# Ternary feed-forward: squares in the first weights' memory, rounding without the wait for the second weights, later key and value casts

**Trace summary.** How to read it: one execution, slowest core, us unless ns; L and a number is a source line. 1 busy time by engine, 2 the same in 40 slices (tenths; PEclk the granted TensorE clock), 3 DMA queues, 4 the chain that set the end, 5 groups by cost and what they waited for, 6 DMA issues and landing times.

```text
span 1425.4 us, 22656 instructions
## 1 busy us (share of the span) xinstructions
PE 1303.2 (91%) x7052; PEld 672.7 (47%) x7052; DVE 1044.3 (73%) x1984; ACT 704.3 (49%) x1715; POOL 725.2 (51%) x742
## 2 busy tenths in 40 slices
PE   6997999999999866888799999979999999999988
PEld 3553444444444334356554454535555445445454
DVE  5556798888989786688866343378887877887864
ACT  4223444454444344687686443455555545555432
POOL 2334676676765555533343331256656665755540
PEclk9999999999999978699999999999999999999999
DMA  7000766756565623000004000055776675675740
GB/s 282 30 30 21 149 136 160 152 136 155 133 161 126 147 108 119 1 1 0 1 1 148 30 30 1 0 117 135 160 168 138 155 175 133 151 171 122 176 100 30
DMA packets 380178, 149.36 MB, mean 105 GB/s; under 512 B 352281, under 2 KB 353945, under 8 KB 379602
## 3 DMA queue, kind: packets, MB, share of 16 engines
q1 hardware_dynamic: 378626, 147.96, 42.9%
q10 hardware_dynamic: 1488, 0.59, 0.2%
HBM read 63.58 MB, written 1.05 MB: 45 GB/s over the span
## 4 chain that ended last, share of the span: by engine, by line
PE 72%; DVE 12%; issue 7%; ACT 4%; POOL 4%; DMA 2%; SPq 0%; DVEq 0%; ACTq 0%; POOLq 0%
PE PS L678 14%; PE PS L679 14%; PE PS L680 14%; PE PS L899 10%; PE PS L914 7%; DVE arena L1963 3%; PE PS L920 3%; DVE arena L1947 2%; PE PS L863 2%; PE PS L731 1%; POOL arena L1584 1%; PE PS L1066 1%; PE PS L851 1%; DMA arena<-x_wv 1%; PE PS L954 1%
## 5 line engine op out<-in xcount | busy, mean ns | idle before, releaser
L678 PE MATMUL PS<-arena 128*128 128x512 f16 (+5 forms) x1164 | 428.5, 370 | 27.4 <-ACT arena L1329 7.9
L679 PE MATMUL PS<-arena 128*128 128x512 f16 (+5 forms) x1164 | 428.8, 370 | 0.0
L680 PE MATMUL PS<-arena 128*128 128x512 f16 (+5 forms) x1164 | 428.0, 369 | 0.0
L1584 POOL TENSOR_SCALAR arena<-arena 128x512 f16<-128x512 f32 (+1 forms) x256 | 279.0, 1090 | 172.6 <-DVE arena L1956 169.4
L1963 DVE SCALAR_TENSOR_TENSOR arena<-arena 128x512 f16<-128x512 f32 (+1 forms) x256 | 272.8, 1066 | 13.8 <-POOL arena L1584 13.0
L1507 POOL TENSOR_TENSOR arena<-arena 128x512 f16<-128x512 f32 (+5 forms) x176 | 213.8, 1226 | 86.2 <-ACT arena L1222 36.6
L1329 ACT ACTIVATE arena<-PS,arena 128x768 f32<-128x768 f32 (+1 forms) x192 | 159.1, 828 | 168.1 <-DVE arena L1947 104.0
L899 PE MATMUL PS<-arena 128*128 128x512 f16 x960 | 237.0, 379 | 2.9 <-DMA arena<-arena 2.9
L1947 DVE TENSOR_REDUCE arena<-PS 128x1 f32<-128x768 f32 (+1 forms) x192 | 165.1, 860 | 46.5 <-PE PS L680 45.6
L678 PEld LDWEIGHTS PS<-arena 128*128 128x128 f16 (+2 forms) x1164 | 116.3, 100 | 160.4 <-issue 27.4
L680 PEld LDWEIGHTS PS<-arena 128*128 128x128 f16 (+2 forms) x1164 | 116.1, 100 | 124.3 <-issue 7.6
(11 more groups left out here) (202 smaller groups left out, 1744.6 us busy)
## 6 DMA issues: line engine op xcount, KB each, us to landing
arena<-x_wq SPq DMA_DIRECT2D x16, 1024.0 KB, 6.1
arena<-x_wo SPq DMA_DIRECT2D x16, 1024.0 KB, 6.3
arena<-arena SPq DMA_TRANSPOSE x256, 3.2
arena<-f_down SPq DMA_DIRECT2D x1, 4096.0 KB, 13.9
arena<-f_up SPq DMA_DIRECT2D x1, 4096.0 KB, 14.0
arena<-ctx SPq DMA_DIRECT2D x2, 1024.0 KB, 12.0
arena<-x_wk SPq DMA_DIRECT2D x2, 1024.0 KB, 9.7
arena<-x_wv SPq DMA_DIRECT2D x2, 1024.0 KB, 14.9
```

The lines of the kernel that those rows point to most:

```text
L678: pe.matmul(ps, lh, rh, start=first, stop=False)
L679: pe.matmul(ps, lh, rl, start=False, stop=False)
L680: return pe.matmul(ps, ll, rh, start=False, stop=last)
L1584: pool.tensor_scalar(m.split[:, h, 0, :], s.prob[:, prob_ring(a, k), :], inv[:, k % 4:k % 4 + 1], 1.0, ALU.mult, ALU.mult).then_inc(s.prob ...
```

**Starting point.**

- median of 3 executions: 1429.86 us (1429.4 to 1429.93)
- profiled execution, its own time: 1427.24 us
- span of that profile: 1425.4 us
- mean granted TensorE clock: 0.968
- TensorE matmul busy: 1303.2 us, 91%
- VectorE, ScalarE, GpSimd busy: 1044.3, 704.3, 725.2 us
- chain of waits: last turns of the second weights, end: 752.6 us
- chain of waits: transposes of the second rounded tile, start: 756.33 us
- chain of waits: second product, first tile (16 matmuls): 758.22 us, takes 5.03 us
- chain of waits: second product, second tile: 764.14 us, takes 3.45 us
- chain of waits: second product ends, projection begins: 775.39 us
- chain of waits: first key transposes of the projection: 783.16 us

**Reference program.**

```python
# layer 2, feed-forward: w_up (2048, 512), w_down (512, 2048)
def _act_quant(x):
    amax = jnp.clip(jnp.max(jnp.abs(x), axis=-1, keepdims=True), EPS, None)
    s = 127.0 / amax
    return jnp.clip(jnp.round(x * s), -128.0, 127.0) / s
def _weight_quant(w):
    wc = jnp.clip(w, -1.0, 1.0)
    scale = jnp.mean(jnp.abs(wc)) + EPS
    return jnp.clip(jnp.round(wc / scale), -1.0, 1.0) * scale
def _bitlinear(x, w):
    return jnp.einsum('bsi,oi->bso', _act_quant(x), _weight_quant(w))
h = jnp.square(jax.nn.relu(_bitlinear(x, w_up)))
return _bitlinear(h, w_down)

# layer 3, attention: keys and values of context and latents
kv = jnp.concatenate([context, latents], axis=1)
k = (kv @ Wk).reshape(bsz, kv_len, KV_HEADS, HEAD_DIM)
v = (kv @ Wv).reshape(bsz, kv_len, KV_HEADS, HEAD_DIM)
k = rms_norm(k, k_norm_w)
```

**Modification.** The squares are written into a new view, `squared`, of the memory of `up` instead of back into `hid`, and GpSimd no longer waits for the row maximum before it squares a tile. Both rounding operations read `squared`, and the second no longer waits for the last turn of the second weights. Since `wkv` lies on the same memory as `squared`, ScalarE's casts of the key weights stand behind the sixth copy of `hidT` instead of the fourth, and those of the value weights behind the eighth instead of the sixth.

```diff
         hid = r.take("hid", [P, NT, FF], F32)
+        squared = up.rearrange("p a b -> p (a b)").rearrange("p (t f) -> p t f", t=NT)
         hidQ = upQ.rearrange("p a b -> p (a b)").rearrange("p (t f) -> p t f", t=NT)
...
-                if n in (3, 5):
-                    act_kv_weights(act, M3, (n // 2 - 1,))
+                if n in (5, 7):
+                    act_kv_weights(act, M3, (n // 2 - 2,))
...
                 pool.wait_ge(f2_relu, 4 * t + 4)
-                pool.wait_ge(f2_peak, t + 1)
-                pool.tensor_tensor(hid[:, t, :], hid[:, t, :], hid[:, t, :], ALU.mult).then_inc(f2_sq, 1)
+                pool.tensor_tensor(squared[:, t, :], hid[:, t, :], hid[:, t, :], ALU.mult).then_inc(f2_sq, 1)
...
                     dve.wait_ge(f2_sq, t + 1)
-                    dve.tensor_scalar(hid[:, t, :], hid[:, t, :], colq[:, 7, t:t + 1], MAGIC, ALU.mult, ALU.add)\
+                    dve.tensor_scalar(squared[:, t, :], squared[:, t, :], colq[:, 7, t:t + 1], MAGIC, ALU.mult, ALU.add)\
                         .then_inc(f2_round, 1)
                 if t:
                     dve.wait_ge(f2_round, t)
-                    dve.wait_ge(wt_hi, turns_of(5)[-1][0] + 1)
-                    dve.tensor_scalar(hidQ[:, t - 1, :], hid[:, t - 1, :], MAGIC, 127.0, ALU.subtract, ALU.min)\
+                    dve.tensor_scalar(hidQ[:, t - 1, :], squared[:, t - 1, :], MAGIC, 127.0, ALU.subtract, ALU.min)\
                         .then_inc(f2_hq, 1)
```

**Estimate beforehand.** The prediction took GpSimd's low parts, next power and first key scaling to bound the projection, leaving 0.8 + 0.9 = about 1.7 us of a possible 4.4; it forecast 1428.2 us, between 1425.6 and 1431.0.

**After the run.** New time over old: 0.9964, so close to no change.

| | before | changed kernel |
|---|---|---|
| median, first comparison (6 executions each) | 1429.89 us (1429.11 to 1430.12) | 1425.58 us (1423.36 to 1426.46) |
| ratio, 95% interval | | 0.9964 (0.9953 to 0.9976) |
| profiled execution, its own time | 1427.24 us | 1426.12 us |
| span of the profile | 1425.4 us | 1424.3 us |
| mean granted TensorE clock in it | 0.968 | 0.967 |

The changed kernel is faster by 4.3 us by the medians, and by 3.4 to 6.7 us by the interval of the ratio. The two profiles differ by only 1.1 us: the first profile of the kernel before is faster than every timed execution beside it.

A forecast was written before the change was run, and what follows sets the result against it.

The forecast's parts named there:

- the band of 0.2%: Whole-kernel outcome within 0.2%, chance 0.70, beside faster 0.21 and slower 0.09.
- Earlier squares and rounding: Ternary feed-forward: squares start about 731.1 instead of 733.52 us; column chain and rounding move forward by 2.4 us.
- Second product at full clock, from 755.3 us: Ternary feed-forward: second product starts near 755.3, not 758.2 us; first tile's 16 matmuls take 3.45, not 5.03 us.
- GpSimd's low parts of the value weights set the end of the stage: Layer 3 projection: low parts end near 776.6, not 775.36 us; power and first key scaling stand behind them.
- The forecast wait of 2 us: TensorE, in front of the first key transposes: the rest of the possible gain becomes a wait of 2 us.
- 4.4 less 1.7: TensorE could reach the projection 4.4 us earlier, but the sum at the projection gives only about 1.7 us.
- The term that was mis-sized: Gain at the projection: 0.8 us from earlier first key scaling plus 0.9 us before TensorE's use, about 1.7 us.
- The strongest way to the other side: Wait of 2 us halves the clock about 6.6 us under dense matmuls, costing 3.3 us: about 1431.4 us.
- Behind it TensorE is dense, and the gain stays: After the first key transposes of the projection: TensorE is dense, so the gain of about 1.7 us stays.

**Why the prediction was wrong in size, and where its mechanism held.**

The forecast was 1428.2 us, and the first comparison gave 1425.58. The main cause of the gain is the stage between the ternary feed-forward's last weight transposes and the first key transposes of the projection: 32.35 us in both profiles of the kernel before, 29.99 and 30.09 us in both of the changed kernel. It is shorter by 2.3 us, where 1.7 were forecast. 2.3 us is 0.16%, and a second comparison of the two kernels on another occasion gave just that, 0.9984 (0.9975 to 0.9993). The first one gave 0.9964 (0.9953 to 0.9976), 1425.58 us, past the lower end of the predicted range of 1425.6 to 1431.0 us and outside the band of 0.2% that had a chance of 0.70; its further 2 us lie outside the stage.

- **Earlier squares and rounding: right.** It was said that GpSimd's squares start near 731.1 us and release VectorE near 745.4 us; they started at 731.17 and did so at 745.44 us. VectorE's operation on four numbers had taken 3.53 us before, ending as GpSimd's square did; after, the one ahead of it took 1.66 us, again to the end of the last square. The Trainium skill ("SBUF — State Buffer", section on who interferes with whom) has an exclusive lock on a port pair that GpSimd and some of VectorE's instructions share, held for a whole instruction; both traces agree, with 3.53 and 1.66 us where neighbours of that size take 0.2 us.
- **Second product at full clock, from 755.3 us: right.** With the rounding no longer waiting for the last weight transposes, the product began at 754.98 us, its first 16 matmuls went from 5.24 to 3.62 us, the granted clock of the 6 us from 752 us from 0.70 to 1.00. But this was not the gain: with only that wait taken out of the kernel before (the release alone) the clock was just as full, and the stage was only 0.3 us shorter (32.05 us), the whole time unchanged (1.0003, 0.9993 to 1.0012), because ScalarE waited for the key weights and cast them ahead of the copies that TensorE needed.
- **The release needs the later casts: true, and the prediction did not say it.** It treated the later casts only as a cost. With the release and the later casts and the squares left as they were, the stage took 30.78 us; with the whole change but the wait put back, 32.76 us. Of the 2.36 us by which the first profiles differ, 1.57 are the pair and 0.8 the earlier squares.
- **GpSimd's low parts of the value weights set the end of the stage: right.** With half of them given to VectorE, the stage shrank by another 1.98 us and TensorE's wait in front of the first key transposes from 1.79 to 0.17 us. The forecast wait of 2 us measured 1.79; by the forecast's own sum, 4.4 less 1.7, it would have been 2.7, so that it came near is luck in part. The whole time did not show the 1.98 us: 1428.02 us, 0.9984 (0.9974 to 0.9993) against the kernel before.
- **The term that was mis-sized: 1.7 us for the stage, measured 2.3.** It was added up from 0.8 us by which the first key scaling would come earlier, measured 1.6, and 0.9 us between the scaling and TensorE's use of it, of which 0.7 were gained. The value casts started at 766.49 us, not 767.1. And GpSimd's power for the next normalisation started at 776.00 us, with the last low part, not at 776.8: VectorE's addition, which the power waits for, took 1.27 us from 772.70 us and so ended at 773.97 us, about when GpSimd's third piece of four did; it did not have to wait for the last.
- **The strongest way to the other side: did not come.** The wait of 1.79 us in front of the key transposes left the clock at full; from 782 to 800 us TensorE was busy throughout at 1.00 in both profiles of the changed kernel. The waits of 0.60 and 1.26 us with the release alone did not bring it down either. The idle time of 2.11 us did, in all three profiles that had it. But this is no rule by length: near 870 us TensorE stood 2.25 us in both profiles of the changed kernel, and the clock stayed at 1.00. Whether a timed execution met a fall behind the 1.79 us is not shown.
- **The step that failed: "Behind it TensorE is dense, and the gain stays".** The sum put nothing for the rest of the program, and the 2 us that the first comparison found there, with the 0.6 us of the term above, took it out of the range. Falls of the clock hundreds of us later differ between the two kernels, or come and go. One near 870 us (worth 1.7 us) was in both profiles of the kernel before and in neither of the changed kernel, one near 942 us (worth 2.0 us) the other way round, so that the two nearly cancel, and one near 1400 us in one of the two profiles of each kernel. The last makes 1.6 of the 2.9 us between the two spans of the kernel before (1425.4 and 1428.3 us). The Trainium skill ("TensorE: Matmul & The Clock Gate", Part 1, on the clock gate) says that the monitor behind the clock runs freely and isn't reset when a kernel starts, so that one kernel meets its changes of clock at different places from run to run; the fall near 1400 us agrees, while those near 870 and 942 us came alike in both profiles of a kernel. The timed executions of the changed kernel spread from 1423.4 to 1428.4 us over both comparisons. A forecast made from the stage alone was 0.6 us too high for the stage and put nothing for this.

What stays open: whether the 2 us by which the first comparison's medians exceed the stage (1.1 to 4.4 us by its interval) belong to the change, by a lasting shift of where the clock falls, or to chance. For the first speaks that in both pairs of profiles the changed kernel was 2.7 to 2.9 us ahead at 1395 us; for the second, that the fall near 1400 us then moved the two pairs about 3 us apart. The intervals of the two comparisons only touch, at 0.9975 to 0.9976. No run held the later falls fixed.

**What to carry to other kernels.**

Taking one wait away pays only if the engine between has nothing else in front of what comes next. Look at its program order (here that of ScalarE, which stood in casts whose weights had not landed), and move that work in the same change. Then ask which chain will end last after the gain, and size it from the rows: here it was GpSimd's splitting of weights, which cut a possible 4.4 us to 2.3. For a change of two or three us in a kernel of 1400, compare the stage itself in two traces, since falls of the clock elsewhere move the total by as much.

**What the hardware showed that I had not expected.**

- The length of an idle time of TensorE did not tell whether the clock would fall. One of 2.11 us in front of the first rounded tile's transposes was followed by half clock in all three profiles that had it, and one of 1.79 us inside dense matmuls in none. One of 2.25 us in front of the same matmul near 870 us was followed by half clock in the first profile of the kernel before and by full clock in both profiles of the changed kernel.
- With an idle time of 2.11 us each time, the low stretch behind it was longer in one execution than in another: the 6 us from 758 us ran at 0.73 and 0.69 in the two profiles of the kernel before, and at 0.96 in the kernel with the wait kept, whose first 16 matmuls then took 3.62 instead of 5.24 us.
- Falls of the clock far behind the change differ between kernels that do the same work there: from 860 to 880 us the clock was 0.91 in both profiles of the kernel before and in the one with shared low parts, and 1.00 in both of the changed kernel and in the one with the wait kept. From 935 to 960 us it was 0.98 and 0.99 in the kernel before and 0.80 to 0.86 in every edited kernel.
